# A recommender on one core: batch tiles in another order, with one more weight slot

**Profiler page.** How to read it: one execution, slowest core, us unless ns; L and a number is a source line. 1 busy time by engine, 2 the same in 40 slices (tenths; PEclk the granted TensorE clock), 3 DMA queues, 4 the chain that set the end, 5 groups by cost and what they waited for, 6 DMA issues and landing times.

```text
span 1107.6 us, 9237 instructions
## 1 busy us (share of the span) xinstructions
PE 598.6 (54%) x3689; PEld 317.4 (29%) x3689; DVE 127.1 (11%) x150; ACT 123.5 (11%) x361; POOL 785.7 (71%) x836
## 2 busy tenths in 40 slices
PE   0077730030049999120036999403006999999998
PEld 0034410010015456010013546201002546534446
DVE  0000011001010202100100202201010011201100
ACT  0010110000001222000001213200000212311112
POOL 6777777777777777777777777777777777777400
PEclk9999665565569999656558999856556999999989
DMA  9976631131134526112125345213114362576584
GB/s 358 393 263 232 194 103 26 27 102 26 26 102 121 179 55 216 27 45 84 27 65 158 93 140 187 57 26 102 26 26 122 102 197 63 189 273 208 209 323 164
DMA packets 63596, 147.81 MB, mean 133 GB/s; under 512 B 17447, under 2 KB 17602, under 8 KB 63554
## 3 DMA queue, kind: packets, MB, share of 16 engines
q1 hardware_dynamic: 34312, 102.87, 26.1%
q0 software_dynamic: 26624, 27.32, 12.4%
q10 hardware_dynamic: 2618, 17.04, 4.0%
HBM read 147.16 MB, written 0.00 MB: 133 GB/s over the span
## 4 chain that ended last, share of the span: by engine, by line
POOL 48%; PE 26%; issue 16%; another core or an unknown queue 6%; DMA 4%; ACT 1%; DVE 1%; SPq 0%; ACTq 0%
POOL rows L401 48%; PE acc L626 18%; DMA slot<-w 3%; PE first_acc L586 3%; PE turned L552 2%; PE acc L573 2%; PE turned L538 1%; PE lin_ps L705 0%; ACT by_batch L460 0%; DVE bags L417 0%; ACT hidden L473 0%; PE first_acc L573 0%; DMA rows<-table,idx_all 0%; DVE feat L425 0%
## 5 line engine op out<-in xcount | busy, mean ns | idle before, releaser
L401 POOL DMA_INDIRECT rows<-table,idx_all x832 | 785.5, 944 | 256.3 <-issue 252.3
L626 PE MATMUL acc<-w_sb,hidden 128*128 128x416 f32 (+3 forms) x1280 | 248.0, 470 | 5.2 <-ACT hidden L473 5.2
L626 PE MATMUL acc<-slot,feat 128*32 128x128 f32 (+4 forms) x1100 | 229.9, 422 | 15.0 <-DMA slot<-w 14.5
L540 PE MATMUL turned<-consts,bags 128*128 128x128 f32 x39 | 10.5, 407 | 414.3 <-DVE bags L417 414.3
L417 DVE TENSOR_REDUCE bags<-rows 128x128 f32<-128x1024 f32 (+2 forms) x78 | 96.2, 1252 | 527.5 <-DMA rows<-table,idx_all 527.5
L626 PEld LDWEIGHTS acc<-w_sb,hidden 128*32 128x32 f32 (+2 forms) x1280 | 121.6, 156 | 109.3 <-issue 89.2
L626 PEld LDWEIGHTS acc<-slot,feat 128*128 128x128 f32 (+2 forms) x1100 | 118.0, 159 | 107.5 <-issue 87.5
L540 PEld LDWEIGHTS turned<-consts,bags 128*128 128x128 f32 x39 | 6.4, 198 | 420.7 <-DVE bags L417 420.3
L425 DVE TENSOR_TENSOR feat<-turned,feat 128x384 f32<-128x384 f32 (+4 forms) x72 | 32.2, 447 | 450.5 <-PE turned L552 412.4
L452 ACT ACTIVATE feat<-turned 128x32 f32<-128x32 f32 (+3 forms) x51 | 14.2, 280 | 510.8 <-PE turned L540 469.8
L460 ACT ACTIVATE by_batch<-acc 128x416 f32<-128x416 f32 (+4 forms) x82 | 37.7, 460 | 246.7 <-PE acc L626 246.7
(11 more groups left out here) (20 smaller groups left out, 66.0 us busy)
## 6 DMA issues: line engine op xcount, KB each, us to landing
slot<-w SPq DMA_DIRECT2D x150, 512.0 KB, 5.2
slot<-w SPq DMA_DIRECT2D x65, 256.0 KB, 3.6
w_sb<-w ACTq DMA_DIRECT2D x2, 6656.0 KB, 39.0
rows<-table,idx_all POOLq DMA_INDIRECT x832, 2.5
w_sb<-w ACTq DMA_DIRECT2D x1, 3328.0 KB, 59.8
w_sb<-w SPq DMA_DIRECT2D x13, 256.0 KB, 5.9
rows<-w SPq DMA_DIRECT2D x4, 512.0 KB, 9.7
w_sb<-w SPq DMA_DIRECT2D x2, 512.0 KB, 4.7
```

Source lines behind the costliest of these rows:

```text
L401: nc.gpsimd.indirect_dma_start(rows[:, (chunk.begin + g) * DIM:(chunk.begin + g + 1) * DIM], None, table_d, bass.IndirectOffsetOnAxis(ap=i ...
L540: last = nc.tensor.transpose(out, bag, ident)
L626: last = nc.tensor.matmul(acc[s][j * m:(j + 1) * m, 0:blocks[s].width], source[:, k], weights[:, column:column + blocks[s].width], start=a ...
```

**Timings so far.**

| | before |
|---|---|
| median of 3 | 1113.03 us |
| profiled execution | 1109.61 us, span 1107.6 us, mean granted clock 0.794 |
| busy: TensorE, GpSimd | 598.6 us (54%), 785.7 us (71%) |
| busy: VectorE, ScalarE | 127.1 us, 123.5 us |
| HBM read | 147.16 MB |

**Task.**

```python
pooled = emb_table[x].sum(axis=2)                 # x: 512 x 26 x 8
feat = pooled.reshape(512, -1)                    # 512 x 1664
for w1, b1, w2, b2 in layers:                     # hidden 1024, 1024, 512
    h = relu(feat @ w1 + b1)
    feat = relu(h @ w2 + b2 + feat)
return sigmoid(feat @ lin_w + lin_b)
```

**Modification.** The tiles are 128, 128, 128, 64, 32 and 32 rows. There are 8 slots for slabs. Small tiles gather their bags in units of 4, 4, 4, 1 (the last tile 4, 4, 2, 1, 1, 1) in place of 13 single ones, and their first product goes through the common function with the four accumulators. The bias b2 of small tiles is no longer a matmul: ScalarE writes the features plus bias beside the features, and VectorE adds that as the residual (in the last tile VectorE adds the bias itself). The last tile's columns start at 0 of the ring of 64 and none is used twice in it.

```diff
-TILES = [32, 128, 128, 128, 64, 32]
+TILES = [128, 128, 128, 64, 32, 32]
...
-REDUCED = {(32, 128): [0, 1, 1, 0], (128, 128): [0, 2, 2, 1], (128, 64): [1, 4, 4, 1], (64, 32): [1, 5, 4, 1]}
+REDUCED = {(128, 128): [0, 2, 2, 1], (128, 64): [0, 4, 4, 1], (64, 64): [0, 3, 2, 0], (64, 32): [0, 6, 4, 1],
+           (32, 32): [3, 4, 3, 0]}
...
-BAG_UNITS = [4, 4, 4, 1]
-
-
-RING, LAST_RING = 64, 32
+BAG_UNITS, LAST_BAG_UNITS = [4, 4, 4, 1], [4, 4, 2, 1, 1, 1]
+
+
+RING, LAST_RING = 64, 64
...
-SLOTS = 7
+SLOTS = 8
...
-        self.bag_units = [1] * FC if self.small else BAG_UNITS
+        self.bag_units = LAST_BAG_UNITS if self.last else BAG_UNITS
+
+        self.late = self.m == TILES[t - 1] // 2 == P // 4
...
-        if self.small and n == 0:
-            return [Block(0, share, 0, share // P)]
...
+        def residual_of(tile):
+
+            return feat_all[:, :, P // 2:P // 2 + tile.m] if tile.small and not tile.last else feat_of(tile)
...
+                    if n < LAYERS and tile.last:
+
+                        dve.wait_ge(bank_done, banks_before(t, 2 * n + 1))
+                        bias = params[:, B2[n]:B2[n] + FC].unsqueeze(2).to_broadcast([P, FC, m])
+                        nc.vector.tensor_tensor(feat, feat, bias, ALU.add).then_inc(residual_ready, 1)
...
+            def add_bias(tile, n):
+
+                feat, residual = feat_of(tile), residual_of(tile)
+                for k in range(FC):
+                    last = nc.scalar.activation(residual[:, k], feat[:, k], ACT.Identity,
+                                                bias=params[:, B2[n] + k:B2[n] + k + 1])
+                last.then_inc(residual_ready, 1)
...
-                            if tile.last or unit == 0:
+                            if not tile.late or unit == 0:
                                 turn_bags(tile, unit)
-                            if not tile.last and unit + 1 < len(tile.bag_units):
+                            if tile.late and unit + 1 < len(tile.bag_units):
                                 turn_bags(tile, unit + 1)
...
-                    if tile.small and p == 0:
-                        first_product(tile)
-                    else:
-                        product(tile, p)
+                    product(tile, p)
```

More of the change, by code:

```diff
@@ L25 @@
 QUAD = QCHUNKS * P + REST
-TILES = [32, 128, 128, 128, 64, 32]
+TILES = [128, 128, 128, 64, 32, 32]
 LAST = len(TILES) - 1
 FIRST_ROW = [sum(TILES[:t]) for t in range(len(TILES))]
-ASIDE = {}
-REDUCED = {(32, 128): [0, 1, 1, 0], (128, 128): [0, 2, 2, 1], (128, 64): [1, 4, 4, 1], (64, 32): [1, 5, 4, 1]}
+REDUCED = {(128, 128): [0, 2, 2, 1], (128, 64): [0, 4, 4, 1], (64, 64): [0, 3, 2, 0], (64, 32): [0, 6, 4, 1],
+           (32, 32): [3, 4, 3, 0]}
 REDUCED_IN = [REDUCED[pair] for pair in zip(TILES, TILES[1:])] + [[0] * 4]
 REDUCED_BEFORE = [0] + [sum(r) for r in REDUCED_IN[:-1]]
-BAG_UNITS = [4, 4, 4, 1]
-RING, LAST_RING = 64, 32
+BAG_UNITS, LAST_BAG_UNITS = [4, 4, 4, 1], [4, 4, 2, 1, 1, 1]
+RING, LAST_RING = 64, 64
 AREA = 16
 LOADED_FIRST = 2 * FPC * LOOKUPS
-SLOTS = 7
+SLOTS = 8
 HEAD = 2
@@ L71, in __init__ @@
         self.last = t == LAST
-        self.aside = sum(ASIDE.get((TILES[t - 1], self.m), [])) if t else 0
-        self.bag_units = [1] * FC if self.small else BAG_UNITS
+        self.bag_units = LAST_BAG_UNITS if self.last else BAG_UNITS
+        self.late = self.m == TILES[t - 1] // 2 == P // 4
     def h_blocks(self, n):
         share = HIDDENS[n] // self.side
-        if self.small and n == 0:
-            return [Block(0, share, 0, share // P)]
         width = max(P, share // 2)
@@ L130, in steps @@
         count, blocks = len(self.order_of(p)), len(self.blocks_of(p))
[L131 to L134, removed]
+        head, whole = self.head(p), count - self.bankwise(p)
+        return ([(at, 0) for at in range(head)]
+                + [(at, s) for at in range(whole) for s in range(1 if at < head else 0, blocks)]
+                + [(at, s) for s in range(blocks) for at in range(whole, count) if s or at >= head])
     def turns_at(self, p):
@@ L139, in turns_at @@
         return self.steps(p).index((whole + (self.bankwise(p) - 1) // 2, 1)) if len(self.blocks_of(p)) > 1 else None
[L141 to L156, removed]
 ALL = [Tile(t) for t in range(len(TILES))]
@@ L171, in features_before, with residuals_before @@
     return sum(LAYERS * (len(tile.f_blocks()) + 1) for tile in ALL[:t]) + n * (len(ALL[t].f_blocks()) + 1)
+def residuals_before(t):
+    return sum(LAYERS for tile in ALL[:t] if tile.small)
 def banks_before(t, p=0):
@@ L228, in lay_out_slabs @@
             order, last = tile.order_of(p), len(tile.blocks_of(p)) - 1
-            multiplied = tile.aside_at(p)[1]
-            for i, (at, s) in enumerate(tile.steps(p)):
+            for at, s in tile.steps(p):
                 if p % 2 == 0 and s == last:
                     uses.append((tile.t, p // 2, order[at][0]))
-                if i in multiplied:
-                    uses.append((tile.t + 1, 0, multiplied[i]))
     return uses
@@ L270 @@
 PARAMS = LIN_W + FC
-BIAS_ROWS = 2 * LAYERS * QUADS
+BIAS_ROWS = LAYERS * QUADS
 def of_block(ap, tile, block):
@@ L294, in recommender @@
         bags = sb("bags", [P, FC, P])
-        feats = [sb("feat0", [P, FC, P]), sb("feat1", [P, FC, P // 2])]
+        feat_all = sb("feat", [P, FC, P])
         hidden = sb("hidden", [P, max(HC), P])
@@ L299, in recommender @@
         params = sb("params", [P, PARAMS])
-        biases = sb("biases", [BIAS_ROWS, QUAD])
+        biases = sb("biases", [BIAS_ROWS, max(HIDDENS) // QUADS])
         lin_b = sb("lin_b", [1, 1])
@@ L306, in recommender @@
         sums = {2: consts[:, HALVES:HALVES + P // 2], 4: consts[:, QUARTERS:QUARTERS + P // 4]}
-        places = []
-        for tile in ALL:
-            places.append(1 - places[-1] if tile.aside else 0)
         def feat_of(tile):
-            return feats[places[tile.t]][:, :, 0:tile.m]
+            return feat_all[:, :, 0:tile.m]
+        def residual_of(tile):
+            return feat_all[:, :, P // 2:P // 2 + tile.m] if tile.small and not tile.last else feat_of(tile)
         def slab_at(slot, width):
@@ L331, in recommender @@
         acc = [bank(f"acc{i}") for i in range(QUADS)]
-        first_acc = bank("first_acc")
         turned = [bank(f"turned{i}") for i in range(2)]
         lin_ps = bank("lin_ps")
[L336 to L341, removed]
         first_idx_in = sem("first_idx_in")
@@ L357, in recommender @@
         unit_ready = sem("unit_ready")
+        residual_ready = sem("residual_ready")
         lin_done = sem("lin_done")
@@ L420, in add_rows, with add_features @@
                     AX.X, ALU.add).then_inc(rows_added, 1)
-            def add_features(u, features, turned_ap):
+            def add_features(u, features, turned_ap, residual):
                 dve.wait_ge(unit_turned, u + 1)
-                nc.vector.tensor_tensor(features, turned_ap, features, ALU.add).then_inc(unit_added, 1)
+                nc.vector.tensor_tensor(features, turned_ap, residual, ALU.add).then_inc(unit_added, 1)
+            dve.wait_ge(small_in, 64)
             for tile in ALL:
-                t, m, feat = tile.t, tile.m, feat_of(tile)
+                t, m, feat, residual = tile.t, tile.m, feat_of(tile), residual_of(tile)
                 for k in range(REDUCED_BEFORE[t], FC):
@@ L435, in _ @@
                         done += 1
+                    if n < LAYERS and tile.last:
+                        dve.wait_ge(bank_done, banks_before(t, 2 * n + 1))
+                        bias = params[:, B2[n]:B2[n] + FC].unsqueeze(2).to_broadcast([P, FC, m])
+                        nc.vector.tensor_tensor(feat, feat, bias, ALU.add).then_inc(residual_ready, 1)
+                    if n < LAYERS and tile.small:
+                        dve.wait_ge(residual_ready, residuals_before(t) + n + 1)
                     if n < LAYERS:
@@ L438, in _ @@
                         for b in tile.f_blocks():
-                            add_features(u, of_block(feat[:, 0:FC - 1], tile, b), by_side(turned[u % 2], tile, b))
+                            add_features(u, of_block(feat[:, 0:FC - 1], tile, b), by_side(turned[u % 2], tile, b),
+                                         of_block(residual[:, 0:FC - 1], tile, b))
                             u += 1
-                        add_features(u, feat[:, FC - 1], turned[u % 2][:, 0:m])
+                        add_features(u, feat[:, FC - 1], turned[u % 2][:, 0:m], residual[:, FC - 1])
         @block.scalar
@@ L452, in copy_bags @@
                 nc.scalar.activation(feat_of(tile)[:, begin:begin + count],
-                                     bag_bank(tile, u)[:, 0:count * tile.m].rearrange("p (k b) -> p k b", k=count),
+                                     turned[u % 2][:, 0:count * tile.m].rearrange("p (k b) -> p k b", k=count),
                                      ACT.Copy).then_inc(bags_copied, 1)
@@ L459, in copy_bank @@
```

(73 more changed lines are left out.)

**Estimate beforehand.** The gathers, the last out near 1042, and the MLP work left after them were taken to bound the end. 981 + 15 + 50 + 15 + 38 = 1099 of span gave about 1102 us, between 1087 and 1116.

**Outcome.** Change in run time: -0.36%.

| | before | after |
|---|---|---|
| median of 20 | 1111.78 us (1108.36 to 1115.43) | 1107.88 us (1103.46 to 1114.34) |
| ratio, 95% interval | | 0.9964 (0.9949 to 0.9978) |
| profiled execution, span | 1109.61 us, 1107.6 us | 1103.46 us, 1101.4 us |

The kernel is 0.36% faster, about 3.9 us: less than the half per cent that I held likely to be passed. The profiled execution of the changed kernel was the shortest of its 20, so its span lies some 4 us under a usual one; a second trace further down shows what differs.

The account below looks back on a forecast made before the run.

Parts of the forecast that it names:

- the half per cent that I held likely to be passed: Whole kernel: chance 0.68 of being faster by more than half a per cent, 0.17 within it, 0.15 slower.
- The sum: End of the kernel: 64-row tile done near 981, then 15 + 50 + 15 + 38, giving 1099 us of span.
- The small tile was put at 65 us: New 32-row tile before the last: about 14.7 us first product, then 50 taken from between 38 and 61 us.
- the last one was put at 53: Last tile: first product 14.7 us, the rest 38 us, with slabs mostly preloaded.
- done near 981: 64-row tile: first product ends near 917, the rest 66.8 us as before, less some 3 us of bias matmuls and slab wait.
- The base of the forecast: Rows of the profiled kernel before: 64-row tile until 1053.6, last tile's first product until 1068.3, everything behind until 1107.6.
- GpSimd's stall: Gathers at 977: the last tile's wait for rows reduced only when the 64-row tile is done; 15 us if slow.
- the bad case: Tail after 911: new 32-row tile takes the first tile's 86 us and GpSimd stalls 15 us at 977; end near 1118.
- adds nothing: Copies and biases moved to ScalarE run beside TensorE's products and cost no time.
- The way to the slower side: Third tile streaming its whole first weights after 911, plus a GpSimd stall: end near 1118 us; slower had chance 0.15.

**Why the prediction was too hopeful.**

**The main cause of the outcome.** The new order is an even trade at best, and the rest of the change brings the gain. Moving a 32-row tile from the front to the place before the last brings the 64-row tile's last gather from 977.98 us (old order, the rest of the change kept) to 910.99, 66.99 us earlier (52 gathers of 1.25 us are 65). But the moved tile then takes 67.06 us of the tail. At the front it ran beside gathers that set the time anyway; here the chain that ended last goes through it, with 21.1 us of waits for slabs of its first weights. With the old order and all the rest of the change the kernel took 1104.67 us, ratio 0.9930 (0.9915 to 0.9946): faster than the whole change at 1107.88, ratio 0.9964 (0.9949 to 0.9978), by intervals that just part (the whole change measured again had 0.9958, 0.9936 to 0.9980, which overlaps). The rest thus brings about 0.70% in the old order, and the new order gives about half of it back. The order without the rest took 1127.58 us, 1.4% slower than before; there the small tile needed 75.23 us, and the 64-row tile was done only 61.69 us earlier. That the slabs hold the small tile back was shown by loading an eighth of each slab in that tile: it took 58.45 us in place of 67.06, and the kernel 1099.38 us, some 8 us less, with the instructions and gathers the same. No more came, as the tile then waited for sums of the last tile's rows, which waited for gathers.

**Where the time was placed right.** The sum was 981 for the end of the 64-row tile, 1046 for the small tile, 1099 for the end of the span. The profiled execution, the shortest of its 20, had 981.98, 1049.04 and 1101.4; that it came so near is luck, as the next paragraph shows. The small tile was put at 65 us and took 67; the last one was put at 53 and took 52.4 to the end of the span. (Of these 53, 38 stood for the work behind its first product, where the rows give 1107.6 - 1068.3 = 39.3.)

**The step that failed: the 64-row tile "done near 981".** That was its value in the shortest of 20 executions. In a usual one (1108.70 us, span 1106.6) it was done at 987.50, and the two tiles behind it took about the same, 67.03 and 50.32 us. Of the 7.6 us by which this span missed the 1099, 6.5 stand at this step and 2.0 at the small tile; the last tile took 0.9 less than it was put at. The forecast had the first product end near 917 as soon as the last rows were there, and the later products run at the pace of before. What happened is that TensorE had multiplied all earlier chunks and stood idle for 3.71 us until the last rows had landed and been summed. Soon after it was back its granted clock fell: the mean was 0.55 over the 5 us from 920 on, between its levels of 1.2 and 2.4 GHz, and eight matmuls of the second product took 3.04 us in place of 1.62. The Trainium skill, page "TensorE: Matmul & The Clock Gate", section "What's actually happening", says that the throttled clock is the default state and that activity releases it; the trace agrees, 0.55 behind the idle time and 1.00 in the same 5 us of the execution that idled 0.64 us. The kernel before fed this product one bag at a time (1.37 us each) and had the clock at 1.00 throughout that stretch of its trace, so its rows could not show this cost.

**The base of the forecast.** The sum stands on rows of an execution of 1109.61 us, but its result was set against the median of 1113.03; over 20 runs the median before is 1111.78. So 2 to 3 us of the forecast gain of 11 were only the distance of that execution from the median.

**The gain was booked to the wrong part.** The forecast had the last tile start near 1046 in place of 1053.6, about 3 us of this from the bias matmuls and the eighth slot and the rest from the order. The runs turn this round: the order costs about 3.8 us on top of the rest, and the rest in the old order earns about 7.5 (1104.67 against 1112.13 on the same chip). In the usual execution the 64-row tile was done 1050.04 - 987.50 = 62.5 us earlier than in the trace of the old order, and the small tile still took 67, so the loss can stand there; this compares single traces and is not shown for the medians. The parts do not add up, as the order alone costs 15.5 us (1127.58 against 1112.13). Of the 7.5 the slot alone makes about 4: with seven slots in the old order the kernel took 1109.68 us, ratio 0.9967 (0.9950 to 0.9985). How it saves them stays open, since the slab waits behind the 64-row tile were 26.9 us with seven slots and 27.5 with eight. A difference of two sums near 67 us, each uncertain by several, should have had a chance near even for the order, and the measured 0.36% lies within the half per cent that was given a chance of 0.17.

**GpSimd's stall.** It was put in the bad case at 15 us and measured 4.67 in the first trace of the changed kernel and 9.07 in the second. It was not on the path: with two sums placed earlier the last gather went out at 1040.9 in place of 1045.2, and the kernel took 1109.58 us, no less. In the first trace the last tile stood 6.67 us waiting for a slab at 1052.46, after those rows had been summed.

**ScalarE's bias "adds nothing".** Nearly so. In the 64-row tile's last layer the product is short, and the 13 bias instructions (3.10 us) stand ahead of the copy that TensorE's next turn needs; TensorE stood idle 0.48 us for it at 976.48, and in the kernel before it did not stop there.

**The way to the slower side** (the small tile at the front tile's 86 us and a stall of 15 us, put at 1118 us, though 981 + 86 + 53 is 1120) did not come with the whole change: in the small tile the core took in 280 GB/s, not the 211 to 219 of the front. With the order alone much of it came. GpSimd stood 15.1 us from 976 on, as the bad case had it, the small tile took 75.23 us, and the kernel was slower than before. So in the new order the rest of the change is worth far more than in the old one, 1127.58 to 1107.88 us.

**What to carry to other kernels.**

A piece of work that hid under another engine's stream is not free to move: before moving it behind the stream, set what the move earns (here 65 us of gathers) against what the piece costs when its loads stand on the path (67 to 75 us), from rows of a like piece under like load. Try each part of a compound change alone; here the part that looked like the point of it gave back about half of what the small parts earned. And where TensorE can run out of work just before a late input, count its idle time and the half clock that can come after.

**What the runs showed of the hardware that I had not expected.**

Finishing early did not pay. In three traces with the larger bag units (the changed kernel's first, the old order with eight slots, the changed kernel with an eighth of the small tile's slabs) the third group of 32 matmuls of the 64-row tile's first product took 4.89 to 5.36 us, the last rows landed 3.26 to 3.42 us behind their gather, and TensorE idled at most 0.64 us. In the other three (the changed kernel's second, the changed kernel with two sums earlier, the old order with seven slots) the same group took 3.67 us, the rows landed after 5.71 to 5.97 us, and TensorE idled 3.71 to 4.88 us, with the lower clock behind it. The longer group is one that met the lower clock itself: TensorE had idled 1.16 to 1.66 us before its bags, and over 2 to 3 us of the group the granted clock was 0.50 to 0.55, where the changed kernel's second trace had 1.00 up to 914. So the half clock came in all six; in the first three it fell on work that had to wait for the last rows anyway. One reading is that a quick group frees its slots early, so that slab loads run beside the last rows; no run here tried it. The Trainium skill, page "DMA: Bandwidth & Descriptors", section "Queues, rings and completion order", has each DMA engine take turns between the queues that have work. The trace is in line with shared engines: a gather lands after 2.5 us in the median of the kernel after, and after 5.1 us between 900 and 912, where the core took in 347 to 375 GB/s up to 910, nearly all of it slabs.
